# Eight-core macaron transformer block: natural-layout halves placed by DMA, folded output projection, unscaled ternary input, queues planned backward

## The chip, the cores and the metric

The kernel runs on the eight cores of one Trainium2 chip. Each core does four of the 32 sequences with its own copy of all weights; no core waits for another. The metric is the device time in microseconds of the slowest core. The engines are TensorE (PE; its weight loads are listed as PEld), VectorE (DVE), ScalarE (ACT), GpSimd (POOL) and SyncE (SP), which issues nearly all DMAs.

## The reference

A sequence is 256 tokens of 128 channels in fp32. Six residual layers follow each other; LN is a layer norm without weights.

```python
x = x + 0.5 * ffn0(LN(x))      # token-shift mix, sigmoid gate, squared relu, W_r, W_k, W_v
x = x + attn0(LN(x))           # softmax(q k^T / sqrt(8)) v over 128-wide heads joined, swapaxes + reshape, w_proj, b_proj
x = x + 0.5 * ffn0(LN(x))
x = x + 0.5 * ffn1(LN(x))      # out = LN(x) @ (ternary(W) * alpha).T + bias
x = x + attn1(LN(x))           # 16 heads of 64: qkv = x @ W_qkv + b; k += sinusoid; softmax; out @ W_out + b_out
x = x + 0.5 * ffn1(LN(x))
```

`ternary(W)` is 1, -1 or 0 by a threshold of 0.7 times the mean absolute weight. In attn0 the output is transposed and reshaped as a 256x128 block before `w_proj`.

## The kernel before, in words

The first five steps (ffn, attn0, ffn, ternary, and the norm of attn1, called "split") are run as four chains, one for each sequence (batch). Each layer is a list of steps with an engine and an estimated duration (`LN_PLAN`, `BIAS_PLAN`, `PLAN`, `APART`, `SHARED`). The layer norm is DVE statistics and moments (`ln_stats`, `ln_moments`), POOL's `ln_deviation` (two instructions), DVE's `ln_normalise`, and two PE transposes (`turn_tokens`, L409); the next layer starts from the updated `x`.

attn1 is a software pipeline over 32 pairs (`Pair`: eight pairs of heads in each of four batches). Queries and keys are projected by three fp32r matmuls each, with every operand split into a high and a low part (L1061 to L1063). DVE adds bias and positions to the keys ("sums", L1335). ACT makes the high parts ("split keys", L1256; "split queries", L1264) and DVE and POOL the low parts ("rest of queries", L1322; "rest of keys", L1351). Each of these four is two instructions of 64 partitions, one for each head of the pair, because each half is written into its own place in `qk_parts` [128, 2, 4, 8, 256], with eight slots of pairs. SP copies the high halves to the other 64 partitions with two DMAs ("place again", L1381). PE then computes the scores for the row maxima (L1079), DVE reduces (L1283), PE turns the maxima (L1085), ACT copies them (L1244), and SP puts them as a row into `q_rest` with two DMAs ("place maxima", L1388), so that the score matmuls (L1100, L1101) subtract them. ACT takes the exponentials (L1218). PE weighs the values (`weigh`, L1116): four matmuls a head with 96 columns, 64 values and ones that sum the weights; each appears as two records. DVE divides both heads (`norm`, L1272, L1275) into `o1`.

One PSUM bank (`MISC`) serves the rest in the order of `MISC_USES`: the values of a batch in four parts (L1163 to L1165, copied by ACT at L1230), four turns of four transposes of the outputs (L1172, copied at L1235), the output projection (`output`, L1122, 16 matmuls a batch), and the last layer: turn, ternary projection (L1191), update (L1311), store (L1395). For the last batch the output is done in pieces (`LAST_OUTPUT`). Ahead of the last ternary turn stand 25 dummy transposes (`KEEP_WARM`, L1186).

The order on each engine is made before the kernel is built by a list scheduler: `could_begin` and `part_ready` give the modelled start of each chain's next step, the engine with the soonest start takes the step that `order` ranks first among those within a slack (`STAGE`, `RANK`, `LEAD`). All queues are in order. Where the model sees PE idle before the first maxima, it adds dummy transposes (`WARM_GAP`, `WARM_SHARE`, L1034).

## Time and profile before

| | |
|---|---|
| time, median of 3 runs | 245.05 us (244.35 to 245.2) |
| the profiled execution's own time | 244.05 us |
| its span on the slowest core (cores 239.9 to 241.4) | 241.4 us |
| busy PE / PEld | 228.9 / 216.0 us (95% / 89%) |
| busy DVE / ACT / POOL | 160.4 / 151.2 / 89.4 us |
| DMA moved, mean rate | 12.91 MB, 53 GB/s |
| chain that ended last | PE 87%, issue 4%, ACT 3%, POOL 2%, DVE 2% |

Busy times are the union of an engine's instructions on the slowest core. Matmuls overlap their neighbours, so the time from one start to the next (the pitch) tells what a matmul costs in a run; a mean duration includes its way through the array.

### The profile page before, as it was taken

To read this page: it belongs to the slowest core of one execution; us is meant where nothing else is said; L and a number is where in the kernel's file an instruction comes from. 1 tells how busy PE (TensorE), PEld (TensorE's weight loads), DVE (VectorE), ACT (ScalarE), POOL (GpSimd) and SP (SyncE) were. 2 spreads that over 40 slices of the span, in tenths; PEclk is the share of its full clock that TensorE was granted. 3 is DMA by queue.
4 is the path that set the end of the run, shared out by engine and by line. 5 is a ranking of instruction groups with operands and counts; after the bars stand their busy time and mean duration, and the time that the engine had idled before them with its cause. 6 is when DMAs were issued, how large, how long until landed. Compare 5 with 4: busy or idle time off the path is not lost.

```text
span 241.4 us, 6841 instructions; the slowest of 8 cores (239.9 to 241.4 us)
## 1 busy us (share of the span) xinstructions
PE 228.9 (95%) x1798; PEld 216.0 (89%) x1798; DVE 160.4 (66%) x429; ACT 151.2 (63%) x354; POOL 89.4 (37%) x143
## 2 busy tenths in 40 slices
PE   6899999898899999999999999999999999999983
PEld 6688798778789999999999999999999999999972
DVE  4667478679998875869757766665876666654131
ACT  5355782589885778686657787763887786334200
POOL 3474247646765322345323323322333322220002
PEclk9799999999999999999999999999999999999999
DMA  4871000013221312111320222221032321100000
GB/s 123 185 231 46 1 3 1 1 46 87 58 57 40 74 44 51 44 47 44 72 63 18 65 53 68 70 68 44 5 87 48 90 67 44 47 2 0 25 0 22
DMA packets 13771, 12.91 MB, mean 53 GB/s; under 512 B 1646, under 2 KB 13608, under 8 KB 13608
## 3 DMA queue, kind: packets, MB, share of 16 engines
q1 hardware_dynamic: 13588, 12.42, 20.9%
q8 instruction: 16, 0.26, 0.4%
q14 instruction: 19, 0.16, 0.2%
q10 hardware_dynamic: 148, 0.07, 0.1%
HBM read 3.49 MB, written 0.52 MB: 17 GB/s over the span
## 4 chain that ended last, share of the span: by engine, by line
PE 87%; issue 4%; ACT 3%; POOL 2%; DVE 2%; POOLq 0%; DVEq 0%; ACTq 0%
PE bank L1116 24%; PE bank L1100 7%; PE bank L1101 6%; PE bank L1079 6%; PE bank L1122 6%; PE bank L1172 3%; PE bank L1061 3%; PE bank L1062 3%; PE bank L1063 3%; PE bank L1034 2%; PE bank L409 2%; PE bank L457 2%; PE bank L451 2%; PE bank L458 2%; PE bank L463 2%
## 5 line engine op out<-in xcount | busy, mean ns | idle before, releaser
L1351 POOL TENSOR_TENSOR qk_parts<-k_sum,qk_parts 64x256 fp32r<-64x256 f32 x64 | 46.7, 730 | 72.8 <-ACT qk_parts L1256 67.6
L1116 PE MATMUL bank<-v,p 128*128 128x96 f32 x512 | 64.7, 274 | 0.1
L1116 PEld LDWEIGHTS bank<-v,p 128*128 128x128 f32 x512 | 61.5, 191 | 1.7 <-issue 0.9
L1283 DVE TENSOR_REDUCE nm<-bank 128x2 f32<-128x512 f32 x64 | 44.0, 688 | 24.5 <-PE bank L1079 24.0
L1218 ACT ACTIVATE p<-bank 128x512 f32<-128x512 f32 x64 | 35.8, 595 | 19.3 <-PE bank L1101 18.4
L1100 PE MATMUL bank<-qk_parts 128*128 128x256 f32 x128 | 34.4, 298 | 0.1
L1264 ACT ACTIVATE qk_parts<-bank,bqkv 64x256 fp32r<-64x256 f32 x64 | 30.0, 469 | 5.1 <-PE bank L1063 2.9
L1101 PE MATMUL bank<-qk_parts 128*128 128x256 f32 x128 | 32.3, 281 | 0.0
L1322 DVE SCALAR_TENSOR_TENSOR qk_parts<-bank,bqkv,qk_parts 64x256 fp32r<-64x256 f32 x64 | 30.6, 479 | 1.7 <-ACT qk_parts L1264 0.6
L1079 PE MATMUL bank<-qk_parts 128*128 128x256 f32 x128 | 28.9, 307 | 0.1
L1256 ACT CAST qk_parts<-k_sum 64x256 fp32r<-64x256 f32 x64 | 25.9, 404 | 2.6 <-DVE k_sum L1335 1.1
L389 POOL TENSOR_SCALAR var_eps<-moments 128x2 f32<-128x2 f32 x24 | 5.6, 232 | 55.1 <-DVE moments L384 54.6
L1100 PEld LDWEIGHTS bank<-qk_parts 128*128 128x128 f32 x128 | 24.2, 189 | 1.4 <-issue 0.5
L1101 PEld LDWEIGHTS bank<-qk_parts 128*128 128x128 f32 x128 | 24.3, 190 | 0.2
L1079 PEld LDWEIGHTS bank<-qk_parts 128*128 128x128 f32 x128 | 20.0, 190 | 1.0 <-issue 0.4
L396 DVE TENSOR_SCALAR xn<-x,moments,rstd 128x128 f32<-128x128 f32 x48 | 16.4, 383 | 6.4 <-POOL rstd L391 6.2
L1061 PE MATMUL bank<-x_hi,wqk_hi 128*128 128x256 f32 x64 | 19.2, 300 | 0.4 <-DVE k_sum L1335 0.4
L1335 DVE SCALAR_TENSOR_TENSOR k_sum<-bank,bqkv,pos 128x256 f32<-128x256 f32 x32 | 15.4, 480 | 5.9 <-PE bank L1063 5.6
L391 POOL TENSOR_TENSOR rstd<-var_eps,minus_half 128x2 f32<-128x2 f32 x24 | 17.0, 710 | 3.6
L1062 PE MATMUL bank<-x_lo,wqk_hi 128*128 128x256 f32 x64 | 18.0, 281 | 0.0
L1063 PE MATMUL bank<-x_hi,wqk_lo 128*128 128x256 f32 x64 | 17.9, 280 | 0.0
L1244 ACT CAST m_rows<-bank 4x128 fp32r<-4x128 f32 x32 | 8.1, 254 | 15.3 <-PE bank L1085 14.7
(137 smaller groups left out, 416.7 us busy)
## 6 DMA issues: line engine op xcount, KB each, us to landing
qk_parts<-qk_parts SPq DMA_DIRECT2D x64, 128.0 KB, 2.5
outputs<-in_L_attn_W_qkv SPq DMA_DIRECT2D x1, 1536.0 KB, 12.7
qk_parts<-m_rows SPq DMA_DIRECT2D x64, 1.0 KB
wout<-in_L_attn_W_out SPq DMA_DIRECT2D x1, 512.0 KB
out<-x SPq DMA_DIRECT2D x4, 128.0 KB, 1.9
x<-in_x SPq DMA_DIRECT2D x1, 384.0 KB, 5.3
w_raw<-in_L_attn_w_qkv SPq DMA_DIRECT2D x1, 192.0 KB, 4.4
x<-in_x SPq DMA_DIRECT2D x1, 128.0 KB, 2.1
```

What stands on the lines that cost most here:

```text
L1061: eng.matmul(out, wqk_hi[:, z, cols], x_hi[:, t.b, :], start=True, stop=False)
L1062: eng.matmul(out, wqk_hi[:, z, cols], x_lo[:, t.b, :], start=False, stop=False)
L1079: mm = eng.matmul(halves(MAX_BANK, S)[:, j, :], q_twice[:, par, t.pr, j * P:(j + 1) * P], k_parts[:, par, t.pr, :], start=True, stop=True)
L1100: eng.matmul(out, k_parts[:, par, t.pr, keys], q_twice[:, par, t.pr, :], start=True, stop=False)
L1101: mm = eng.matmul(out, k_ones[:, par, t.pr, keys], q_rest[:, par, t.pr, :], start=False, stop=True)
L1116: mm = eng.matmul(o_pair()[:, par, j, :], p1[:, t.slot, par, c, j * P:(j + 1) * P], v1[:, c, 2 * t.pr + par, :], start=(c == 0), stop=(c = ...
L1218: eng.activation(p1[:, t.slot, par, :, :], halves(S_BANK[par], S), ACT.Exp, scale=ATTN1_SCALE).then_inc(q["exp_ready"], 1)
L1256: eng.copy(k_ones[r, par, t.pr, :], k_sum[r, t.slot, :]).then_inc(q["k_hi_ready"], 1)
L1264: eng.activation(q_twice[r, par, t.pr, :], banks[Q_BANK][r, 0:S], ACT.Identity, bias=bqk[r, 0, t.pr:t.pr + 1]).then_inc(q["q_hi_ready"], 1)
L1283: eng.tensor_reduce(nm1[:, t.slot, par * J:(par + 1) * J], halves(MAX_BANK, S), AX_X, ALU.max, negate=True).then_inc(q["max_ready"], 1)
L1322: eng.scalar_tensor_tensor(out=q_rest[r, par, t.pr, :], in0=banks[Q_BANK][r, 0:S], scalar=bqk[r, 0, t.pr:t.pr + 1], in1=q_twice[r, par, t. ...
L1351: eng.tensor_tensor(k_parts[r, par, t.pr, :], k_sum[r, t.slot, :], k_ones[r, par, t.pr, :].bitcast(F32), ALU.subtract).then_inc(q["k_lo_re ...
```

## The change

Halves: the four parts of a pair's queries and keys are made by one instruction each, on all 128 partitions, into `halves_of` [128, 2, 4, 256]. SP then issues two DMAs "cross" (high parts to the other head's partitions, as "place again" did) and two DMAs "place" (all four parts, 64 partitions each) into `qk_parts`, which has four slots now; a crossing or placement waits for the scores four pairs back, and a split waits until the halves of two pairs back have landed. Row maxima wait for all four DMAs.

Folded projection: W_v and W_out of each head become one 128x128 matrix, made and split in the setup (`vo_*`, through bank 3). Values are 128 wide in eight parts a batch, and `weigh` has 129 columns with one column of ones. There are no output turns and no output projection. DVE divides the even head and adds it to `x`; for the odd head ACT divides, POOL adds up `odd_sum`, and DVE adds that with the last pair. For the first eight pairs both heads share one bank, from then on each has its own.

Ternary layers: the ternary weight loses its mean over the inputs, so the unscaled `x` is turned and projected, and the result is scaled by `rstd` in the update. attn0 weighs with probabilities against scaled projection weights ("share", "mix"), which leaves out its turned probabilities, its division and its projection step.

Planner: durations, hops between engines and stage numbers are new; the plan is made four times, each time ranked by the latest starts worked out backward from the plan before, and the best by its modelled end is kept.

```diff
-G = 2
+G = 4
-VW = 96
+VW = C + 1
-WARM_GAP, WARM_SHARE = 0.109, 0.409
+WARM_GAP, WARM_SHARE = 0.374, 0.02
+PLANS, REPLAN_SLACK = 4, 0.25
+SLOTS = 4
...
-        qk_parts = sb("qk_parts", [P, 2, 4, PAIRS, S], F32R)
+        qk_parts = sb("qk_parts", [P, 2, 4, SLOTS, S], F32R)
+        halves_of = sb("halves_of", [P, 2, 4, S], F32R)
...
+        def vo_turn_pe(half):
...
+                for i in range(HALF_PAIRS):
+                    at = 2 * HD + (half * HALF_PAIRS + i) * P
+                    mm = pe.transpose(banks[VO_BANK][:, i * P:(i + 1) * P], w1_raw[:, at:at + P], ident[:, :])
+        def vo_pe(i):
...
+                if i:
+                    pe.wait_ge(u["vo_lo"], i)
+                for k in range(HALF_PAIRS):
+                    mm = pe.matmul(banks[VO_BANK][:, k * P:(k + 1) * P], wvT[r, half * HALF_PAIRS + k, :],
+                                   wout[r, half * HALF_PAIRS + k, :], start=True, stop=True)
...
-                ("pe", "turn probs", 0.43), ("act", "turned probs", 0.48), ("dve", "denominators", 0.1, SIDE),
-                ("pe", "weigh", 0.85), ("act", "divide", 0.32), ("pe", "project", 0.43), ("dve", "update", 0.34))
+                ("dve", "share 0", 0.52, SIDE), ("act", "exp 1", 0.68), ("dve", "share 1", 0.52), ("pe", "mix", 0.9),
+                ("act", "mixed", 0.59), ("pe", "weigh", 0.86), ("dve", "update", 0.42))
...
+        def tern_update(dve, q, s, y):
+            dve.wait_ge(q["y_ready"], s + 1)
+            dve.wait_ge(q["rstd"], s + 1)
+            dve.wait_ge(q["bias_added"], s + 1)
+            for j in range(J):
+                dve.scalar_tensor_tensor(out=x[:, s, j, :], in0=y[:, j, :], scalar=rstd[:, s, j:j + 1],
+                                         in1=x[:, s, j, :], op0=ALU.mult, op1=ALU.add).then_inc(q["updated"], 1)
...
-            PLAN = LN_PLAN + BIAS_PLAN + (("act", "turned", 0.27), ("pe", "project", 0.43), ("dve", "update", 0.34))
+            PLAN = (("pe", "turn", 0.22, SIDE), ("dve", "stats", 0.57), ("act", "turned", 0.38, SIDE),
+                    ("pool", "bias", 0.74, SIDE), ("dve", "moments", 0.34), ("pe", "project", 0.45, SIDE),
+                    ("pool", "deviation", 1.05), ("dve", "update", 0.7))
...
-        MISC_USES = [(0, 0, "output", 2, 2), (0, 1, "turn", 0, 1), (1, 1, "values", 0, 0), (2, 0, "turn", 1, 1),
...
+        MISC_USES = [(0, 1, "values", 7, 1)] + [(1 + k, 1, "values", k, 0) for k in range(5)] + [
+            (6, 0, "tern turn", 0, 1), (6, 1, "values", 5, 0), (7, 0, "tern project", 0, 1), (7, 1, "values", 6, 0)]
...
-                 ("pool", "rest of keys"), ("pool", "deviation", "bias"),
-                 ("sp", "place again"), ("sp", "place maxima"), ("sp", "store")]
+                 ("pool", "rest of keys"), ("pool", "add odd"), ("pool", "bias", "deviation"),
+                 ("sp", "cross"), ("sp", "place"), ("sp", "place maxima"), ("sp", "store")]
...
+        best, first = None, order
+        for _ in range(PLANS):
+            end, starts = latest(plan(first))
+            if best is None or end < best[0]:
+                best = end, {name: list(steps) for name, steps in chain_steps.items()}
+            first = lambda s, starts=starts: starts[s, place[s]]
...
+            def divide_odd(t):
...
+                for j in range(J):
+                    eng.activation(o_odd[:, k % 2, j, :], o_head(t, 1)[:, j, 0:C], ACT.Copy,
+                                   scale=rden1[:, t.slot, 1, j:j + 1]).then_inc(q["odd_divided"], 1)
...
+            def divide(t, par):
...
+                eng.reciprocal(rden1[:, t.slot, par, :], o_head(t, par)[:, :, C]).then_inc(q["rden_ready"], 1)
...
+                for j in range(J):
+                    eng.scalar_tensor_tensor(out=x[:, t.b, j, :], in0=o_head(t, par)[:, j, 0:C],
+                                             scalar=rden1[:, t.slot, par, j:j + 1], in1=x[:, t.b, j, :],
+                                             op0=ALU.mult, op1=ALU.add).then_inc(q["x_added"], 1)
...
+                if name == "cross":
...
+                    eng.wait_ge(q["q_hi_ready"], t.n + 1)
+                    eng.wait_ge(q["k_hi_ready"], t.n + 1)
+                    wait(eng, q["scores_ready"], 2 * (t.n - SLOTS + 1))
                     for par in range(2):
                         r, o = HALF[par], HALF[1 - par]
+                        eng.dma_start(qk_parts[o, par, 0:3:2, t.at, :].bitcast(F32),
+                                      halves_of[r, t.slot, 0:2, :].bitcast(F32)).then_inc(crossed[t.at], 16)
+                elif name == "place":
+                    eng.wait_ge(q["q_lo_ready"], t.n + 1)
+                    eng.wait_ge(q["k_lo_ready"], t.n + 1)
...
+                    for par in range(2):
+                        r = HALF[par]
+                        eng.dma_start(qk_parts[r, par, :, t.at, :].bitcast(F32),
+                                      halves_of[r, t.slot, :, :].bitcast(F32)).then_inc(placed[t.at], 16)
```

## Rows read from the trace of the kernel before

**Rows 1.** The page, busy tenths in 40 slices of the span: PE and its granted clock.

```profile
PE   6899999898899999999999999999999999999983
...
PEclk9799999999999999999999999999999999999999
```

**Rows 2.** Windows: busy us (instructions) of PE, PEld, DVE, ACT, POOL; clock, DMA share, GB/s.

```profile
50.00:60.00 10.00, 8.81 (x62) 7.74 (x61) 9.22 (x23) 8.88 (x24) 5.93 (x9) 1.00 0.33 79
60.00:70.00 10.00, 9.04 (x58) 7.57 (x58) 9.72 (x30) 8.00 (x22) 7.51 (x13) 1.00 0.23 55
...
150.00:160.00 10.00, 10.00 (x84) 9.72 (x83) 6.87 (x15) 8.23 (x19) 3.14 (x5) 1.00 0.26 62
```

**Rows 3.** Chain that ended last, tail: start us, us, what.

```profile
227.88 1.76 PE bank L1116 x16
...
234.99 0.23 POOL var_eps L389
...
235.35 0.72 POOL rstd L391
...
236.66 0.57 PE bank L409 x2
...
238.80 0.42 DVE x L1311
```

**Rows 4.** The same chain, whole span, its longest pieces.

```profile
143.68 0.44 PE bank L1191 x4
...
164.35 1.76 PE bank L1116 x16
166.22 1.79 PE bank L1122 x16
...
171.02 0.44 PE bank L1172 x4
...
184.43 0.44 PE bank L1191 x4
```

**Rows 5.** The same chain from 40 to 75 us.

```profile
48.23 0.24 PE bank L1163
...
61.88 0.74 POOL qk_parts L1351
...
62.76 0.73 POOL qk_parts L1351
```

**Rows 6.** The page, groups of instructions: count | busy us, mean ns | idle before, releaser.

```profile
L1351 POOL TENSOR_TENSOR qk_parts<-k_sum,qk_parts 64x256 fp32r<-64x256 f32 x64 | 46.7, 730 | 72.8 <-ACT qk_parts L1256 67.6
...
L1264 ACT ACTIVATE qk_parts<-bank,bqkv 64x256 fp32r<-64x256 f32 x64 | 30.0, 469 | 5.1 <-PE bank L1063 2.9
...
L1256 ACT CAST qk_parts<-k_sum 64x256 fp32r<-64x256 f32 x64 | 25.9, 404 | 2.6 <-DVE k_sum L1335 1.1
```

**Rows 7.** Timeline of the tail: start us, us, engine, line, operation [idle before].

```profile
229.82 0.18 DVE L1272 RECIPROCAL rden<-bank 128x4 f32<-128x4 f32 x1 [3.96 <-PE bank L1116]
...
233.41 0.29 DVE L1291 TENSOR_TENSOR x<-x,bank 128x128 f32<-128x128 f32 x1 [2.81 <-PE bank L1122]
...
233.59 2.89 PE L1186 MATMUL bank<-ident 128*128 128x128 f32 x25
...
236.92 0.72 POOL L402 TENSOR_TENSOR x<-x,btern_b 128x256 f32<-128x256 f32 x1 [0.85 <-DVE xn L396]
```

**Rows 8.** Lines of PE over the span: count | busy us, mean ns | idle.

```profile
L1034 PE MATMUL bank<-ident 128*128 128x128 f32 x57 | 10.1, 277 | 0.0
```

**Rows 9.** Timeline of SP, 140 to 170 us: first start, us to the last issue's end.

```profile
140.18 1.29 SPq L1388 DMA_DIRECT2D qk_parts<-m_rows  x2
141.62 1.47 SPq L1381 DMA_DIRECT2D qk_parts<-qk_parts  x2
```

**Rows 10.** Source line 1381, the crossing: issue ns min/median/max, then landing.

```profile
L1381 SPq DMA_DIRECT2D qk_parts<-qk_parts x64: 590/646/1097, 49.8 to 206.8; - x64
...
DMA to landing us min/median/max: 2.4/2.5/3.9
```

More of the change, by code:

```diff
@@ L772, in misc_before @@
             return None
-        def last_normed(t):
-            if PAIRS - 1 in (last_output(t, 0) or ()):
-                return NB - 1
-            use = misc_use(t, 0)
-            return use[2] if use and use[:2] == ("output", OUT_LAST) else None
-        STAGE = {"keys": 0, "queries": 0, "sums": 0, "split keys": 0, "split queries": 0, "rest of keys": 0,
-                 "rest of queries": 1, "place again": 1, "maxima 0": 3, "maxima 1": 3, "turn maxima": 3,
-                 "turned maxima": 3, "place maxima": 3, "scores 0": 5, "scores 1": 5, "exp 0": 5, "exp 1": 5,
-                 "weigh even": 5, "weigh odd": 6, "norm": 6}
@@ new lines, in macaron_kernel @@
+        PART_US = {("pe", "maxima"): 0.236, ("pe", "weigh"): 0.9, ("pe", "scores"): 0.475, ("pe", "keys"): 0.354,
+                   ("pe", "queries"): 0.354, ("pe", "turn"): 0.11,
+                   ("act", "exp"): 0.59, ("act", "turned"): 0.27, ("act", "split"): 0.45, ("act", "misc"): 0.59,
+                   ("dve", "rest"): 0.48, ("dve", "maxima"): 0.69, ("dve", "even"): 0.9, ("dve", "odd"): 0.15, ("act", "divide"): 0.6, ("pool", "add"): 0.75,
+                   ("dve", "finish"): 0.91, ("dve", "sums"): 0.48,
+                   ("dve", "tern"): 0.7,
+                   ("pool", "rest"): 0.75, ("pool", "deviation"): 1.05, ("pool", "bias"): 0.75, ("sp", "place"): 1.0, ("sp", "cross"): 1.0,
@@ L835, in misc_freed, with b_at @@
             if before is None:
[L836 to L839 removed]
+                return layer_end(VO, VO_GROUPS) + HOPS["dve"]
+            return misc_done("dve" if before[0] == "tern project" else "act", before)
+        def b_at(b):
+            return (b + 1) * PAIRS + FINISH_AT
@@ L841, in misc_ready @@
         def misc_ready(engine, t, place):
[L842 to L848 removed]
+            what, part, b = misc_use(t, place)
@@ L849, in misc_ready @@
             if engine == "act" and what == "values" and b > 0:
-                return max(misc_done("pe", use), done("pe", "weigh odd", (b - 1) * PAIRS + (part // J + 1) * PG - 1))
-            if engine == "dve" and what == "tern project":
-                return max(misc_done("pe", use), done("pool", "bias", t.n - 1))
+                return max(misc_done("pe", (what, part, b)), done("pe", "weigh odd", (b - 1) * PAIRS + (part // J + 1) * PG - 1))
+            if engine == "dve":
+                return max(misc_done("pe", (what, part, b)), done("pool", "bias", b_at(b)), done("pool", "deviation", b_at(b)))
@@ L927, in macaron_kernel @@
-        ATTN0_W, TERN_W, SPLITS, BIASES, ZEROS = range(NB, NB + 5)
+                free_at = odd_done(n - 1) if apart(t) else done("dve", "even", n)
+                if n == APART_FROM:
+                    free_at = max(free_at, *(layer_end(s, END) + HOPS["dve"] for s in range(NB)))
+                return max(done("act", "exp 1", n), free_at)
+            if name == "even":
+                return done("pe", "weigh even", n)
+            if name == "odd" and on_dve(t, 1):
+                return max(done("pe", "weigh odd", n), done("pool", "add odd", n - 1))
@@ L937, in macaron_kernel @@
+        LOOP = NB + 7
         CHAINS = LOOP + len(PARTS)
@@ L975, in could_begin @@
                 return NEVER
-            hop = 0.0 if last[s] is None else CHAIN if last[s] == engine else HOP
+            if 0 < s < NB:
+                noted.append((("step", s - 1, layer, step), 0.0))
+            if last[s] is not None:
+                noted.append((("main", s), HOPS[last[s]]))
+            hop = 0.0 if last[s] is None else HOPS[last[s]]
             begin = max(free[engine], ready[s] + hop)
@@ new lines, in latest @@
+        def latest(tasks):
+            end = max(begin + us for begin, us, *_ in tasks)
+            taken, need, starts = {name: [] for name in chain_steps}, [end] * len(tasks), {}
+            for i in sorted(range(len(tasks)), key=lambda i: -tasks[i][0] - tasks[i][1]):
+                begin, us, engine, name, needs = tasks[i]
+                stop = need[i]
+                for k, (other, until) in enumerate(taken[engine]):
+                    if until <= stop - us:
+                        break
+                    stop = min(stop, other)
+                else:
+                    k = len(taken[engine])
+                taken[engine].insert(k, (stop - us, stop))
+                starts[name] = stop - us
+                for earlier, lag in needs:
+                    need[earlier] = min(need[earlier], starts[name] - lag)
+            return end, starts
```

792 lines of the change are left out of this document (397 added, 395 removed).

## The prediction

> **What bounds the kernel now.** I read the busy slices first [rows 1]: PE is at nine tenths or more from the fifth slice to the end but a few, and the granted clock is at its upper level (2.4 GHz) from about 20 us on. A busy PE isn't yet a full one, because matmul ends are modelled, so I turned to the weight loads in the windows [rows 2]: PEld is busy 9.72 us of 10 in the middle, but 7.74 and 7.57 at 50 to 70 us, where DVE and ACT stand at 8.0 to 9.7. So there are three stages: a front (to about 70 us) in which PE waits for other engines, a loop (70 to 229 us) in which PE is full, and a tail (from 229.64 us) that is a chain through all engines [rows 3]. In the loop the chain in order of time is PE runs without a gap [rows 4]; there, time is PE work. The last ternary projections of batches 0 and 1 start 40.75 us apart (143.68 and 184.43 [rows 4]), so eight pairs take 40.75 and one pair 5.09 us.
>
> **The loop: PE work taken out and put in.** Prices are pitches of unbroken runs. (1) The output projection goes: 128 records, 16 in 1.79 us [rows 4], so 0.112 each. Of these 20 come after the last weighing (12 and 8 in the tail), 108 before it: 108 x 0.112 = -12.1. (2) The turns of the outputs go: 16 runs of four at 0.44 [rows 4], one of them in the tail: 15 x 0.44 = -6.6. (3) Values double, from 4 to 8 parts a batch: 16 more parts of three matmuls at 0.24 [rows 5] = +11.5. (4) Weighing widens from 96 to 129 columns. Its pitch is 1.76/16 = 0.110 at 96 columns, and the output matmuls, at 128 columns, have 0.112 [rows 4]: the weight load sets it, not the columns. 512 x 0.002 = +1.0, with 0 and +2 as ends. Together: -6.2, or about 0.28 less for a pair in the steady part (0.45 + 0.22 - 0.36 - 0.03): 4.81 us a pair.
>
> Does another engine become the bound at 4.81? ACT is the next, 8.23 of 10 [rows 2]. A pair loses one of two halves each of the query split (469 ns) and the key split (404 ns) [rows 6], trades half an output turn for half a values copy, and gains two scaled copies of 128 columns, which I bound by one half split each: at most 0.94 in 7 pairs of 8, so between -0.9 and nothing. POOL loses one 730 ns half [rows 6] and gains the odd sum, bounded by the 128x256 bias addition, 0.72 [rows 7]: level. DVE gains and loses one such instruction each. None is near.
>
> **The front.** (5) From 50 to 70 us the weight loads fall short of the middle's by 2.0 and 2.15 us [rows 2], 4.1 in all. The chain there runs through the twin half instructions, for example two key remainders on POOL of 0.74 and 0.73 in a row [rows 5]; one 128-partition instruction takes their place at the price of one half. I take -3; ends 0 and -4.1. What is late next is PE itself, or DVE (9.72 of 10 [rows 2]). (6) The fold of W_v and W_out is new: 8 transposes (0.11) and 16 matmuls of two records (0.112), 0.9 + 3.6 = 4.5 us of PE, with six ACT copies and four DVE subtractions, in a serial chain through one bank. Cover: the 57 dummy transposes [rows 8], 57 x 0.11 = 6.3 us, which the new gap settings nearly abolish. It must end before the first weighing. I take +1; ends 0 and +4.5 (no cover). Nor does the loss of the dummies lower the clock, I think: at 60 to 70 us there is no dummy left to speak of, 58 matmul records stand against 84 in the middle, and the clock is 1.00 [rows 2]. (7) Attention 0 drops divide and project from each chain and gains scaled weights; PE work is level (16 transposes, 16 project and 32 weigh records become 32 and 16 of double length). The ternary layer no longer waits for its normalisation (0.6) and turns while statistics run. A shorter chain helps only where PE isn't full; I take -1, ends -3 and +1 (a worse order of the queues).
>
> **The tail.** Last weighing ends at 229.64 (227.88 + 1.76), last update at 239.22 (238.80 + 0.42) [rows 3]. (8) New, from the same end: reciprocal as now (229.82 [rows 7]), then two scaled additions of 0.29 [rows 7], x complete at 230.7. But the 25 dummy transposes stand ahead of the last ternary turn on PE's queue: 25 x 0.11 = 2.7, to 232.4, and the turn with its way out 0.57 [rows 3], to 232.95. POOL's queue has bias ahead of deviation, and bias now waits for that turn: 0.1 + 0.72 [rows 7] to 233.8, then the deviation: 1.1 (var_eps at 234.99 in the old tail, rstd's end 236.07 [rows 3]), to 234.95. Copy and projection take 1.57 from the turn's end (237.23 to 238.80 [rows 3]) and are ready at 234.5. Update: two of 0.29, end at 235.6 in place of 239.22: -3.6. Ends: -6 if something else covers the dummies, -2 if the bias waits longer.
>
> **DMA and its queue.** (9) This is what the trace doesn't show. A pair's copies on SP's queue go from four to six: two crossings and two row placements now (1.29 for two rows, 1.47 for two crossings [rows 9]), and two placements of four halves more. From row issue to crossing issue there pass 1.44 us (140.18 to 141.62 [rows 9]), so the waits cost 0.15 a group: 1.44 + 1.62 + 1.62 = 4.68 us for a pair if a placement costs what a crossing does. That is 97% of 4.81. Behind each waiting placement are queued the next pair's rows, for which PE's scores wait. Bytes go from 256 to 768 KB a pair. Now 62 GB/s make a share of 0.26 [rows 2], so 238 GB/s would be all, and 768 KB take 3.3 us of 4.81. The Trainium skill (DMA: Bandwidth & Descriptors, Specifications) gives a ceiling of 435 GB/s, by which an estimate would be 1.8 us; the row shows shares that rise faster than that, and I go by the row. Landing (2.5 now, at most 3.9 [rows 10]) becomes longer, and the ring of four slots lets a crossing go only after the scores four pairs back; the old kernel had eight. I take +2 for stalls; ends 0 and +8.
>
> **Sum.** -12.1 - 6.6 + 11.5 + 1.0 - 3 + 1 - 1 - 3.6 + 2 = -10.8. The profiled execution took 244.05 (span 241.4, 2.65 around it): 233.3. It lies 1.0 below the median of the runs, 245.05; I add 0.7 and say 234.0. Terms 4 to 9 give the likeliest case a range of its own, 229 to 238.
>
> **Rivals.** (A) SP's queue or the four slots set the pace, mildly. Only the steady part counts, 24 pairs or so: each 0.1 us above 4.81 costs 2.4. With 4.9 to 5.2 a pair: 237 to 243. For: 97% without any stall in a queue in strict order. Against: the issue hardly depends on what is copied (0.65 for a row, 0.73 for 128 runs [rows 9]). 0.18. (B) The same mechanism beyond its point: the gain of 11 is gone at 11/24 = 0.46 above 4.81, that is 5.27 a pair, 0.1 more for each of the six issues than supposed. If placements cost like the dearest crossing (1.10 [rows 10]), the pair takes 4.68 + 2 x 0.37 = 5.4 and the time is 248. 0.08. (C) Weighing goes with its columns: 512 x 0.110 x 33/96 = +19 in place of +1: 252. The Trainium skill (TensorE: Matmul & The Clock Gate, Step-by-step, FILL) has throughput as purely N cycles. By that rule it would be so; the rows with 96 and 128 columns at one pitch [rows 4] speak against it. 0.02. (D) The front gains more, since all of the 4.1 at 50 to 70 us and most of the fillers before it are there to be had: 225 to 229. 0.09. (E) The changed queues give back what the work saves, by orders that don't fit; nothing is measurable: 245. 0.03. Forecast: 0.60.
>
> **How the numbers follow.** About 0.5% (1.2 us) is what a measurement here can tell from no change. Faster: 0.60 + 0.09 + 0.17 of A = 0.86; within: 0.04; slower: B, C = 0.10. The range leaves out D's lower part and B and C: 228 to 243.
>
> **What would show it.** Right: no output matmul or output turn; 8 weighings in about 0.9 us; batches about 38.5 us apart; PEld near 9.7 through the loop; SP issues of about 0.7; last update 6 us after the last weighing, with the 25 dummies and then bias, deviation in between. Wrong: PE idle in the loop before maxima (waiting for placements) or before scores (rows queued behind placements); placements of 1 us on SP; a pair over 5.2 us; weighings of 8 above 1.1; a clock below 1.00 at 20 to 60 us, where the dummies were.

## The result and the profile after

The changed kernel takes 259.21 us (median of 4, 257.76 to 261.12) against 245.12 (244.35 to 245.64): 1.058 times as long, interval 1.051 to 1.066. The forecast of 234.0 was wrong in sign. The profiled execution took 259.65 us with a span of 257.8, 16.4 more than before. Executions in which one die ran slower at a lower clock, or that lie over 1.5% above the fastest of their kernel, are left out of the times here and below.

The page of the changed kernel, busy tenths of PE, its clock and the shares of the chain that ended last (beside [rows 1]):

```profile
PE   6789689798797989799899989999998999996993
...
PEclk9999999999999999999999999999999999998899
...
SPq 34%; PE 30%; DMA 20%; issue 8%; ACT 4%; POOL 1%; DVE 1%; ACTq 0%; DVEq 0%; POOLq 0%
```

The chain, once runs of PE [rows 4], is now first of all SP's queue and DMA landings. The windows (columns as in [rows 2]) show PE short of work in the first and full neither there nor in the middle:

```profile
60.00:70.00 10.00, 6.99 (x36) 5.33 (x37) 5.10 (x16) 4.28 (x11) 3.08 (x6) 1.00 0.96 196
150.00:160.00 10.00, 9.22 (x71) 8.58 (x71) 5.91 (x16) 6.10 (x16) 2.49 (x4) 1.00 0.66 157
```

No weight-load sum reaches the 9.72 of [rows 2], while the DMA share went from 0.26 to 0.66. To see where the time went I cut both traces at the first key projection and at the first matmul of the even weighing of pairs 0, 8, 16, 24 and 31 (PE's timeline). The slowest cores, in us; the last line is the median of the eight cores of the changed kernel, to which the runs below are held:

| | to first keys | to pair 0 | pairs 0-8 | 8-16 | 16-24 | 24-31 | 31 to end | span |
|---|---|---|---|---|---|---|---|---|
| before | 47.3 | 24.6 | 39.5 | 41.7 | 41.0 | 33.7 | 13.7 | 241.4 |
| after | 54.4 | 21.0 | 55.9 | 38.8 | 42.9 | 34.5 | 10.2 | 257.8 |
| after, median core | 52.0 | 20.9 | 57.0 | 38.9 | 42.8 | 32.6 | 10.2 | 255.6 |

All of the loss lies ahead of pair 8. The slowest core is 3.5 us later at the first weighing and loses 16.4 more in eight pairs; the median core is 1.0 later and loses 17.5. From pair 8 to 31 the slowest cores take 116.4 before and 116.2 after, 5.06 a pair (the sum of the median core's stretches is 114.3), and the end gives back 3.5.

Not all of that is waiting. By count times pitch, an estimate, the matmuls that stand between the first weighing and pair 8's make 46.5 us of work, where it was 37.8. TensorE now does there attention 0 of one sequence (some 3.5 us), five more parts of values (3.5) and more of pair 8's scores, so 8.7 of the 16.4 is work that stands in this stretch now.

The tail came as forecast. Its chain (start us, us, what; beside [rows 3]):

```profile
249.69 2.73 PE bank L1287 x25
...
252.84 0.73 POOL x L469
...
253.78 0.23 POOL var_eps L457
...
254.15 0.72 POOL rstd L459
...
255.03 0.35 DVE x L704
```

The last weighing ends at 249.69; dummies, turn, bias, deviation and the two updates of 0.35 and 0.26 follow in the order foretold, and the last ends 5.95 us later (forecast 5.96). Weighing kept its pitch with 129 columns, too: one piece of the chain is sixteen matmuls in 1.78 us, 0.111 each, where [rows 4] had 1.76 at 96:

```profile
131.41 1.78 PE bank L1254 x16
```

What holds the first pairs shows well in core 5, at pair 1's even weighing. ACT's timeline, then PE's (start us, us, what, [idle before <- releaser]):

```profile
79.62 0.40 ACT L1365 CAST halves_of<-k_sum 128x256 fp32r<-128x256 f32 x1 [3.15 <-DMA qk_parts<-halves_of]
79.93 0.47 ACT L1371 ACTIVATE halves_of<-bank,bqkv 128x256 fp32r<-128x256 f32 x1
80.30 0.59 ACT L1328 ACTIVATE w_raw<-bank 128x512 f32<-128x512 f32 x1
80.78 0.63 ACT L1348 ACTIVATE o_odd<-bank,rden 128x128 f32<-128x128 f32 x2
```

```profile
78.64 0.40 PE L1212 MATMUL bank<-qk_parts 128*128 128x256 f32 x2
81.55 2.04 PE L1254 MATMUL bank<-v,w_raw 128*128 128x129 f32 x8 [2.51 <-ACT o_odd L1348]
```

The split of the keys writes into `halves_of`, which has two slots, so it waits 3.15 us until the placement of two pairs earlier has landed (median landing 4.0 us, 2.5 for a crossing). ACT's queue is in order: the exponential and pair 0's odd divide stand behind it, and PE, which weighs both heads into one bank up to pair 8, waits for that divide, 2.51 us. The eight matmuls then take 2.04 us; cores without the fall below take 1.13 for the same ones. The windows of the same core (columns as in [rows 2]) say why:

```profile
78.00:80.00 2.00, 1.04 (x7) 0.75 (x5) 0.00 (x0) 0.38 (x2) 0.00 (x0) 1.00 0.50 118
80.00:82.00 2.00, 0.45 (x2) 0.48 (x3) 1.47 (x3) 1.88 (x6) 1.69 (x4) 0.89 0.80 170
82.00:84.00 2.00, 2.00 (x11) 1.92 (x10) 1.09 (x3) 0.06 (x1) 0.63 (x1) 0.50 0.34 107
84.00:86.00 2.00, 2.00 (x16) 2.00 (x15) 0.86 (x3) 1.30 (x4) 0.00 (x0) 0.75 0.00 1
```

The granted clock went from 1.00 to 0.50 (1.2 GHz) after PE had been idle for most of 79 to 81.5 us, and came back at about 85. Cores 1, 3, 5 and 7 waited 2.39 to 2.80 us at this place, fell, and take 58.0 to 59.7 us for pairs 0 to 8; cores 0, 2, 4 and 6 waited 1.29 to 1.42, did not fall, and take 55.5 to 55.9. Such a wait is not always followed by a fall, though: core 0 of the run with six ring slots below waited 2.78 us at the same place (its weighing starts at 86.78) and kept 1.00.

In the steady part SP never rests (its timeline, three groups of two issues a pair: crossings, placements, rows of maxima; [rows 9] has the rows and crossings of before; below it the chain of 135 to 205 us by line):

```profile
149.80 1.37 SPq L1480 DMA_DIRECT2D qk_parts<-halves_of  x2
151.36 1.27 SPq L1490 DMA_DIRECT2D qk_parts<-halves_of  x2
152.72 1.95 SPq L1496 DMA_DIRECT2D qk_parts<-m_rows  x2
154.88 1.36 SPq L1480 DMA_DIRECT2D qk_parts<-halves_of  x2
```

```profile
by line: SPq L1496 27.2%; SPq L1480 24.3%; SPq L1490 20.5%; issue 10.3%; DMA qk_parts<-halves_of 5.9%; SPq L1503 1.6%; PE bank L1295 1.4%; PE bank L1212 1.4%; PE bank L1254 1.3%; PE bank L1233 1.1%; PE bank L1232 1.0%; SPq L67 0.6%; PE bank
```

A pair takes 5.08 us of SP (149.80 to 154.88). A placement is cheap to issue (0.6); what grew are the two rows behind it, from 1.29 [rows 9] to 1.95.

### The profile page after: what moved, and what is told of

It is laid out like the page before. It is cut to its first block, busy times and chain, and to the rows that moved or that the text cites. A ratio compares the mean times of both kernels' runs of the same rounds, so it can differ in the third digit from the quotient of the medians.

```text
span 257.8 us, 6696 instructions; the slowest of 8 cores (253.0 to 257.8 us)
## 1 busy us (share of the span) xinstructions
PE 226.5 (88%) x1621; PEld 205.6 (80%) x1621; DVE 156.3 (61%) x477; ACT 135.3 (52%) x343; POOL 79.5 (31%) x134
## 4 chain that ended last, share of the span: by engine, by line
SPq 34%; PE 30%; DMA 20%; issue 8%; ACT 4%; POOL 1%; DVE 1%; ACTq 0%; DVEq 0%; POOLq 0%
DMA qk_parts<-halves_of 12%; SPq L1480 11%; SPq L1496 10%; SPq L1490 9%; PE bank L1254 8%; DMA w_raw<-in_L_attn_W_qkv 7%; PE bank L1232 2%; PE bank L1233 2%; DMA qk_parts<-m_rows 2%; PE bank L1212 2%; PE bank L389 1%; PE bank L612 1%; PE bank L623 1%; PE bank L1287 1%; PE bank L518 1%
## 5 line engine op out<-in xcount | busy, mean ns | idle before, releaser
L1254 PE MATMUL bank<-v,w_raw 128*128 128x129 f32 x512 | 69.1, 279 | 3.3 <-ACT o_odd L1348 2.1
L1254 PEld LDWEIGHTS bank<-v,w_raw 128*128 128x128 f32 x512 | 64.2, 193 | 6.7 <-issue 5.0
L1438 POOL TENSOR_TENSOR halves_of<-k_sum,halves_of 128x256 fp32r<-128x256 f32 x32 | 23.5, 735 | 76.4 <-ACT halves_of L1365 71.7
L1328 ACT ACTIVATE w_raw<-bank 128x512 f32<-128x512 f32 x64 | 37.5, 595 | 16.3 <-PE bank L1233 15.9
L1456 POOL TENSOR_TENSOR odd_sum<-o_odd,odd_sum 128x256 f32<-128x256 f32 x24 | 17.5, 731 | 48.0 <-ACT o_odd L1348 48.0
L1393 DVE SCALAR_TENSOR_TENSOR x<-bank,rden,x 128x128 f32<-128x128 f32 x72 | 22.0, 346 | 6.5 <-DVE rden L1387 6.4
L1348 ACT ACTIVATE o_odd<-bank,rden 128x128 f32<-128x128 f32 x56 | 17.5, 364 | 14.5 <-DVE rden L1387 14.0
L1337 ACT COPY v<-bank 128x512 f32<-128x512 f32 x32 | 18.8, 587 | 7.2 <-PE bank L1282 7.1
L1371 ACT ACTIVATE halves_of<-bank,bqkv 128x256 fp32r<-128x256 f32 x32 | 15.1, 473 | 13.0 <-DMA qk_parts<-halves_of 8.7
L459 POOL TENSOR_TENSOR rstd<-var_eps,minus_half 128x2 f32<-128x2 f32 x24 | 17.5, 727 | 3.9 <-POOL var_eps L457 0.5
L1414 DVE SCALAR_TENSOR_TENSOR halves_of<-bank,bqkv,halves_of 128x256 fp32r<-128x256 f32 x32 | 15.3, 479 | 5.4 <-ACT halves_of L1371 5.4
## 6 DMA issues: line engine op xcount, KB each, us to landing
w_raw<-in_L_attn_W_qkv SPq DMA_DIRECT2D x1, 1536.0 KB, 17.5
```

The lines of the kernel that those rows point to most:

```text
L1254: mm = eng.matmul(o_head(t, par)[:, j, :], p1[:, t.slot, par, c, j * P:(j + 1) * P], v1[:, c, 2 * t.pr + par, :], start=(c == 0), stop=(c ...
L1328: eng.activation(p1[:, t.slot, par, :, :], halves(S_BANK[par], S), ACT.Exp, scale=ATTN1_SCALE).then_inc(q["exp_ready"], 1)
L1393: eng.scalar_tensor_tensor(out=x[:, t.b, j, :], in0=o_head(t, par)[:, j, 0:C], scalar=rden1[:, t.slot, par, j:j + 1], in1=x[:, t.b, j, :], ...
L1438: eng.tensor_tensor(k_lo[:, t.slot], k_sum[:, t.slot, :], k_hi[:, t.slot].bitcast(F32), ALU.subtract).then_inc(q["k_lo_ready"], 1)
```

## The experiments

Stretches are medians of the eight cores. Times are medians of the timed runs; the kernel before, timed again beside each group of runs, had medians of 244.2 to 245.5 us.

**Source slots, ring, SP's queue, placements undone.** The first run gives `halves_of` four slots.

```diff
-        halves_of = sb("halves_of", [P, 2, 4, S], F32R)
+        halves_of = sb("halves_of", [P, SLOTS, 4, S], F32R)
...
-                    wait_halves_placed(eng, t.back(2))
+                    wait_halves_placed(eng, t.back(SLOTS))
```

> The changed kernel with four slots instead of two in the buffer of the natural-layout halves, and not one instruction moved. Theory L (landing): in the first eight pairs ScalarE's splits stand in order behind placements that take 4.0 us to land, 25.5 us of waits in 22 places (L1365 16.8, L1371 8.7), with the odd divides, exponentials and copies queued behind them; with four slots the split of pair n waits for pair n-4, and these waits nearly go: pairs 0 to 8 fall from 7.0 us each to 5.0-6.0, 244 to 251 us in all. Theory R (ring): it is the four-slot ring of the operands, cross(n) right behind scores(n-4), that turns at its own pace, and SP's queue; then the splits' waits only move to SP and PE, and the time stays at 256 to 260.

252.38 us, ratio 1.030 (1.025 to 1.036), 6.8 less than the changed kernel. Pairs 0 to 8 take 51.0 us in every core, and 8 to 31 take 113.5. Pair 1's weighing waits 0.53 us in place of 1.3 to 2.8, and no core shows a lower clock at 80 to 90 us. ACT's waits for landings in pairs 0 to 8 are gone. In the changed kernel they are 12.0 us in nine places (core 2, 75 to 131 us: line <- what, us in total, times, longest):

```profile
ACT halves_of L1365 <- DMA qk_parts<-halves_of: 7.6, 5, 2.0
ACT halves_of L1371 <- DMA qk_parts<-halves_of: 4.4, 4, 2.0
```

Theory L holds: two slots cost 6.8 us. The 11.5 us by which the eight pairs still stand above the 39.5 of before are the 8.7 us of added work and 2.8 more.

The second run gives the ring `qk_parts` six slots.

```diff
-SLOTS = 4
+SLOTS = 6
```

> The changed kernel with six slots instead of four in the ring of the stacked operands (the natural halves stay at two slots), all queues in the same order. Theory R: crossings no longer wait for the scores of four pairs before, pairs 0 to 8 fall from 7.0 us to about 5.5 each, 245 to 250 us. Theory L: the splits still wait for landings two pairs back, so under 3 us are gained, 255 to 259 us.

Only one of its five executions counts (255.39; the others took 259.4 to 273.5), so the time decides nothing. In the profiled one pairs 0 to 8 take 56.2, 0.8 less, where theory R wanted 5.5 us a pair, 44 in all. The ring is not what holds the first pairs.

In the third the maxima's issues are taken off SP's queue and put on ACT's, right behind the copy there (the deletion on SP's side isn't shown):

```diff
                     eng.copy(m_rows[:, t.slot, :], ...).then_inc(q["mT_copied"], 1)
+                    eng.wait_ge(q["mT_copied"], t.n + 1)
+                    for par, row in ((0, D), (1, 0)):
+                        eng.dma_start(q_rest[row:row + 1, par, t.at, :]...).then_inc(m_placed[t.slot], 16)
```

> The changed kernel with the two issues of each pair that place the row maxima taken from SP's queue to ScalarE's, right behind the copy of the turned maxima; all else in the same order. Theory S (SP's queue paces the pairs after the eighth: 4.9 us of issue time in 5.03 us a pair, of which the maxima's two take 0.8 and 1.1): SP falls to 2.6 us a pair, pairs 8 to 31 go from 5.06 to about 4.8, -5 to -7 us, 252 to 254 us. Rival: ScalarE, with 2 x 0.6 us more a pair in an order that has exponentials behind it, becomes the late one, or the first eight pairs alone hold the time: 258 us or more.

260.52 us; 8 to 24 take 80.4 instead of 81.7. SP now waits for ACT, and ACT for its own issues (waits of 132 to 210 us, columns as above):

```profile
ACT halves_of L1377 <- issue: 19.1, 11, 2.3
```

```profile
SPq L1481 <- ACT halves_of L1377: 24.0, 13, 2.7
```

Two issues of rows took 1.67 us on ACT (153.59), with the queries' split behind them. The bound moved; this run doesn't decide theory S.

The fourth, the in-place kernel, undoes the placements: ring of eight slots, halves written in place as before.

```diff
-                    eng.copy(k_hi[:, t.slot], k_sum[:, t.slot, :]).then_inc(q["k_hi_ready"], 1)
+                    for par in range(2):
+                        r = HALF[par]
+                        eng.copy(k_ones[r, par, t.at, :], k_sum[r, t.slot, :]).then_inc(q["k_hi_ready"], 1)
...
-                elif name == "place":
```

> The changed kernel with its placements undone: the splits are written in place again, 64 partitions at a time (two instructions each on ScalarE, VectorE and GpSimd), only the crossings go by DMA, eight slots in the ring, and the plan's terms follow; fold, ternary layers, weighing, odd heads' divide and tail as in the changed kernel. If the placements are the loss (theories L, R and S together), the prediction's sum without its placement term comes out: 230 to 238 us. If the front (+3.5 us at the first weighing) or the shared bank of the first eight pairs is much of it, 240 us and above.

254.17 us, ratio 1.039 (1.034 to 1.043): 5 less than the changed kernel, but not the sum of the prediction. Pairs 0 to 8 fall to 49.3, 8 to 24 take 82.7 (81.7 in the changed kernel). So even without any placement the rest of the change is 9.9 us slower than the kernel before (244.31 beside it). Part of that is the clock (windows of its slowest core):

```profile
59.00:61.00 2.00, 1.61 (x8) 1.13 (x8) 1.84 (x8) 1.88 (x6) 1.52 (x3) 1.00 0.06 15
61.00:63.00 2.00, 0.67 (x3) 0.52 (x4) 1.55 (x6) 1.63 (x4) 1.49 (x4) 0.94 0.51 118
63.00:65.00 2.00, 1.66 (x5) 0.85 (x5) 1.59 (x4) 0.56 (x2) 1.59 (x3) 0.50 0.58 135
...
67.00:69.00 2.00, 2.00 (x10) 1.86 (x9) 1.70 (x3) 0.94 (x3) 1.26 (x2) 0.50 0.01 1
```

PE pauses at 61 to 63 us, works at 1.2 GHz until about 69, and all eight cores show it (0.66 to 0.76 over 60 to 70). From first keys to pair 0 this kernel takes 23.0 us, the four-slot one 19.4.

**The front.** Casts of W_qkv behind the first chain's exponentials again, in the finished queues:

```diff
+        for name, behind in (("act", (0, 1, "exp 1")), ("dve", (0, 1, "share 1"))):
+            steps = chain_steps[name]
+            until = [step[1:4] for step in steps].index(behind)
+            late = [step for step in steps[:until] if step[1] == SPLITS]
+            steps[:until + 1] = [step for step in steps[:until + 1] if step[1] != SPLITS] + late
```

> The changed kernel with one edit of two queues: the first two weight casts of W_qkv on ScalarE stand behind the first sequence's attention-0 exponentials again, as in the kernel before, with the matching remainders on VectorE. Theory F (front): in every core of the changed kernel the first cast starts when W_qkv lands (22.2 to 26.3 us) and the exponentials of the first chain wait behind it (23.7 to 27.4, against 20.3 to 21.8 before); moved, the exponentials start at 21 to 22, the first keys at 49 to 50 instead of 51 to 54.4, the cores agree within 2 us and the whole falls by 3 to 5 us, to 254 to 256. Rival: the first keys wait for the last remainder of W_qkv or for the fold, and stay where they are: 258 to 260.

258.84 us; the first keys come at 51.4, 0.6 earlier. Theory F falls but for that.

```diff
-                for k in range(HALF_PAIRS):
+                for k in [*range(HALF_PAIRS)] * 2:
                     mm = pe.matmul(banks[VO_BANK][:, k * P:(k + 1) * P], wvT[r, half * HALF_PAIRS + k, :],
```

> The changed kernel with the products of the fold (W_v by W_out, 32 matmuls of 0.112 us) done twice, the second time into the same place: 3.6 us more of TensorE's work ahead of the first weighing. The prediction's cover (idle TensorE time of the front, 16 us before the first keys) makes that worth 0 to 1 us. Rival: the products stand on the first chain's path, and the first keys come 2 to 3.6 us later, and the end with them.

263.50 us, 4.3 more for 3.6 us of work: first keys 54.7 (+2.7), the end of the median core +4.1. The fold isn't covered. The other way, on the four-slot kernel (`range(1)` in the same line):

> The four-slot kernel of the first run with 28 of the 32 products of the fold left out (one of each group stays; the folded weights are then not those of the reference): 3.1 us less of TensorE's work ahead of the first weighing. If the fold is on the first chain's path, as its doubling says (first keys 2.7 us later, end 4.1 us later), the first keys come 2.5 to 3 us earlier (median of the cores 52.1 to about 49.3) and the end 3 to 4 us earlier, 248 to 249.5. If only added work hurts and the fold as it stands is covered, under 1 us.

252.06 us with 28 of the 32 products left out (the folded weights are then not the reference's), no less than with the whole fold (252.38). The first keys do come 2.1 earlier (50.0) and pair 0 1.9 earlier, but pairs 8 to 16 take 0.7 and 24 to 31 1.2 more, cores 2 and 6 with a clock of 0.84 and 0.88 at 230 to 240 us. The fold is on the way to the first weighing, and the time won there is given back behind it.

**TensorE's work.** If PE is the bound of a stretch, work added there shows and work removed is gained. Four runs add eight dummy transposes ahead of the even weighing, 7.0 us in eight pairs (pairs 8 to 15 here; 24 to 31 and 0 to 7 in the others):

```diff
+                if par == 0 and 8 <= t.n < 16:
+                    for _ in range(8):
+                        eng.transpose(banks[o_bank(t, par)][:, 0:P], ident[:, :], ident[:, :])
```

> The changed kernel with eight dummy transposes (0.109 us each) ahead of the even weighing of pairs 8 to 15: 7.0 us more of TensorE's work in pairs 8 to 15, nothing else moved. Theory P: TensorE is the bound of these pairs (work 38.5 us of 38.8 in this stretch), so the weighing of pair 16 comes 5 to 7 us later and the whole is 5 to 7 us longer, 264 to 266. Theory S (SP's queue paces them): most of it is hidden, 0 to 2 us.

> The same eight dummy transposes in pairs 24 to 31 instead. Theory P: with the last sequence's output matmuls gone and no keys, queries or values of a next sequence to do, TensorE has 28 us of work in the 36 us of these pairs and is not their bound, so that 7.0 us more cost 0 to 2 us: the work that the change removes there was worth little. Rival: TensorE's work still sets them, and the end comes 5 to 7 us later, as in pairs 8 to 15.

> The in-place kernel of the fourth run with eight dummy transposes (0.109 us each) ahead of the even weighing of pairs 0 to 7, 7.0 us of TensorE's work. Theory W (work): without placements these eight pairs are bound by TensorE's own work, 46 to 47 us of the 49.3 us they take (the kernel before had 38.8 in 39.5), so most of the 7 us shows: pairs 0 to 8 take 54 to 56 us. Rival: something else holds them (chains, the shared bank, ScalarE's order), and they stay under 52.

> The changed kernel with the same eight dummy transposes in pairs 0 to 7. Theory L: there the splits' waits for landings hold the pairs (57.0 us for 46 to 47 us of work), TensorE has some 9 us idle in the stretch, and the 7 us are mostly hidden: 57 to 60 us. Rival: TensorE's idle time there is no slack that work can fill, and the pairs take 62 to 64.

| 7.0 us more in | stretch before and with it | shown of 7.0 | time, with the rise |
|---|---|---|---|
| changed kernel, pairs 0-7 | 57.0, 58.3 (pair 0's own ahead of it, +0.7) | 2.0 | 263.59, +4.4 |
| changed kernel, pairs 8-15 | 38.9, 42.6 (next eight -0.9) | 2.8 | 262.78, +3.6 |
| changed kernel, pairs 24-31 | 32.6, 34.6 (pair 24's own in the eight before, +0.9) | 2.9 | 262.13, +2.9 |
| in place, pairs 0-7 | 49.3, 54.0 (pair 0's own ahead of it, +0.7) | 5.4 | 261.37, +7.2 |

In the changed kernel part of the added work is hidden in each stretch, most in the first eight pairs; 2.9 to 4.4 us of it reach the time. Without placements 5.4 show in the stretch and all of it in the time. Two more runs take work away: two of the three value products are left out, 14.9 us; the values are then less exact.

```diff
-                    eng.matmul(out, hi, wvo_lo[:, heads, :]..., start=False, stop=False)
-                    eng.matmul(out, lo, wvo_hi[:, heads, :]..., start=False, stop=True).then_inc(q["v_ready"], 1)
```

> The in-place kernel of the fourth run with one of the three value products (high by high); high by low and low by high are left out, so the values are less exact. That is 64 matmuls of 0.233 us less, 14.9 us of TensorE's work, of which 4.2 us in pairs 0 to 8, 7.5 us in pairs 8 to 24, and 1.9 us ahead of the first weighing. Theory W (TensorE's work bounds these pairs without placements): pairs 0 to 8 fall from 49.3 to 45.5-47, pairs 8 to 24 from 82.7 to 76-79, pairs 24 to 31 stay, the whole falls by 6 to 10 us to 244-248. Rival (the five in-order queues and the pair's own chain pace it at some 5 us a pair whatever TensorE does): under 3 us.

> The same two value products left out of the changed kernel. Theory L (placements bound the first eight pairs): pairs 0 to 8 stay within 2 us of 57.0, although TensorE has 4.2 us less to do there; pairs 8 to 24 (81.7 us) fall by 2 to 4 us, and the whole by 3 to 6, to 253-256. Rival (TensorE's work is the bound in the changed kernel too): 8 to 12 us less, 247-251.

In place 250.44 us (3.7 less), pairs 0 to 8 at 48.2 and 8 to 24 at 81.4: 2.4 us of 11.7 come back. In the changed kernel 258.98 against 259.21, with 57.5 and 81.3: nothing, where 3 to 6 us were expected. My theory W falls as to removal. More work costs time, less work hardly saves any: the pairs stand at a second bound, right under PE's, at some 5.1 us a pair. What it is in the in-place kernel no run shows. PE's largest wait there, 135 to 205 us, is ahead of a pair's row maxima, for ACT's copy of the turned maxima of the pair before, and the kernel before has none in that stretch:

```profile
PE bank L1209 <- ACT m_rows L1345: 2.2, 4, 0.6
```

**The ternary part alone on the kernel before.** The turn takes `x`, the weights lose their mean over the inputs, and the update applies the deviation:

```diff
-                    turn_tokens(eng, t_f, b, halves(MISC))
+                        mm = eng.transpose(halves(MISC)[:, j, :], x[:, b, j, :], ident[:, :])
...
-                    eng.tensor_tensor(x[:, b], x[:, b], halves(MISC), ALU.add).then_inc(t_f["updated"], 1)
+                        eng.scalar_tensor_tensor(out=x[:, b, j, :], in0=halves(MISC)[:, j, :], scalar=rstd[:, b, j:j + 1],
+                                                 in1=x[:, b, j, :], op0=ALU.mult, op1=ALU.add).then_inc(t_f["updated"], 1)
```

> The kernel before with one part of the change alone: the last ternary layer without scaled input (weights with the mean over the inputs taken out, the raw x turned, 1/deviation applied at the update); halves, values, output matmuls and all else as before. Theory: this part is the tail's gain of the changed kernel as far as it does not come from the output matmuls: the deviation now runs beside the turn and the normalising step is gone, about 1.0 + 0.6 us and a hop less between the last update and the store, so the tail falls from 12.1 us to 9.5-10.5 and the whole by 1.5 to 2.5 us, 242 to 243.5. Rival: the tail's gain comes from the folded output projection alone, and this kernel stays within 0.5 us of the kernel before.

245.00 us, ratio 1.001 (0.998 to 1.004); the tail falls from 11.9 to 11.7. By difference the tail's gain comes from the output projection that is no longer there, as the rival has it. That isn't shown outright: in this run's chain the 25 dummies stand for 2.73 us ahead of the turn (235.05 to 237.78), where in the kernel before they ran beside the norm. So they may hide what the ternary part is worth. The folded projection was not run alone.

**The clock and the dummies.** Three runs: the front's dummies by the rule of the kernel before, on the four-slot kernel; the same with three more a pair in pairs 0, 1 and 24 to 31; and the front's dummies alone on the in-place kernel.

```diff
-WARM_GAP, WARM_SHARE = 0.374, 0.02
+WARM_GAP, WARM_SHARE = 0.109, 0.409
```

> The four-slot kernel of the first run with dummy transposes in the front's gaps again, by the rule of the kernel before (37 of them ahead of the first maxima). Theory K (clock): without them TensorE's granted clock falls in some cores in the front (0.84 at 20-50 us in the slowest core, first keys at 57.2 there against 50.7-53.0 in the other cores); with them no 10-us window between 20 and 60 us is under 0.95, the first keys of all cores come within 3 us, and the whole falls from 252.4 to 247-249. Rival: the late first keys are the late weight load alone, the dummies stand in the chains' way as the fold does (37 x 0.109 = 4.0 us), and the time is 252 or more.

> The same with three dummy transposes more ahead of the even weighing of pairs 0, 1 and 24 to 31 (0.33 us a pair). Theory K: no core shows a window under 0.95 at 220 to 240 us, and pairs 24 to 31 take 32.4 to 33.2 us in every core instead of 32.4 with 34.1 to 34.5 in one or two cores; the whole is within 1 us of the run before it. Rival: the dummies cost their 3 us and the time is 3 us over the run before it.

> The in-place kernel of the fourth run with the same dummies in the front's gaps. All its cores showed a clock of 0.66 at 60:70 us, two thirds of that window at half speed, some 3 us lost. Theory K: if the front's missing dummies are the reason, that window is 0.95 or more and the whole falls from 254.2 to 250-251.5. Rival: the pause that the clock follows (TensorE waiting at 59 to 65 us for the sums, the maxima and GpSimd's split of the keys) lies behind the first maxima, where no dummies stand, so the window stays at 0.66 and the time at 254.

253.95, 254.45 and 255.44 us: none is faster than its kernel without them, and the 1.3 to 2.1 us by which they lie above it are within the intervals. The fall at 60 to 70 us stays in all eight cores of the last (0.66 to 0.83). Only the dummies of the last eight pairs do what was expected of them: no core falls at 220 to 240 us, where four of the eight did in the run with the front's dummies alone (one did with no dummies at all). But pairs 24 to 31 take 33.9 us with them, 34.5 with the front's alone, and 32.4 with none. The missing dummies are not the cause.

**Crossings from POOL's queue**, on the four-slot kernel, behind the split of the keys:

```diff
                     rest_of_keys(eng, t)
+                    eng.wait_ge(q["q_hi_ready"], t.n + 1)
+                    wait(eng, q["scores_ready"], 2 * (t.n - SLOTS + 1))
+                    for par in range(2):
+                        eng.dma_start(qk_parts[o, par, 0:3:2, t.at, :]...).then_inc(crossed[t.at], 16)
```

> The four-slot kernel of the first run with the two crossings of each pair issued from GpSimd's queue, right behind its split of the keys, instead of SP's; SP keeps four issues a pair. Theory S: SP falls from about 5.0 us of issue a pair to 3.4-3.7, TensorE's own 4.8 become the bound, and pairs 8 to 24 fall from 81.1 us (5.07 a pair) to 77-79, the whole from 252.4 to 247-250. Rival 1: the pairs' pace is the coupling of all the in-order queues, and nothing is gained (81 us, 252). Rival 2: GpSimd's own issues are so long, or its queue holds the crossings back so far, that the pairs get slower: over 254.

271.62 us, ratio 1.113 (1.106 to 1.119): rival 2. POOL's queue stands for the ring (its waits, 135 to 205 us), and the adding of the odd heads stands behind it:

```profile
POOL qk_parts L1454 <- PE bank L1233: 26.8, 10, 6.4
```

Pairs 0 to 8 take 68.5, pairs 8 to 16 42.9 (39.3 with four slots), and a crossing's median landing is 4.0 us in place of 2.5. Pairs 16 to 24 take 39.6, the least of any kernel here (41.8 with four slots, 41.0 before), 4.95 a pair, and SP is no longer in the chain of 135 to 205 us; but pairs 8 to 24 together take 82.4, more than the 81.1 with four slots and the 77 to 79 that theory S expected. That speaks for theory S in the last eight of these pairs, if not cleanly; over all sixteen other waits take the gain back.

No version tried beats the kernel before.

## Why the prediction was wrong

**Term 9 failed, and is the largest.** I took +2 for stalls, between 0 and +8, and saw the four-slot ring. The two-slot source stands in the section on the change, but I put no time to it, nor to what ACT queues behind the wait for it; four source slots give 6.8 us back. SP's issue time was 0.2 too high for a group of placements and 0.66 too low for the two rows behind it, so that 4.68 became 5.03 to 5.08 and SP's issues 72% of the chain of the pairs after the eighth. That is rival A's pace, 4.9 to 5.2, and 24 x 0.25 = 6 us more than the forecast's 4.81. Rival B's direction was right for a reason that it didn't give: two placements took 1.27 to issue, not 2.2. My own sign for being wrong, PE waiting behind placements, is what the trace shows, by way of ACT.

**Terms 1 to 3 were right as work and wrong as time.** By pitch times count, dummies left out, TensorE has about 9 us more to do up to pair 8 and 13 less behind it (counted in the in-place kernel, whose TensorE instructions are the same). The 13 us less gave 3.5 in the tail and 1 to 2 in the pairs of the median core; the 9 us more are most of the loss. I had read "PE full" [rows 2] as "time is PE work" without asking what stands right under it, and summed the work without asking in which stretch it stands. Runs 16 and 17 show that taking work away saves next to nothing in these pairs, so -6.2 was about 0. These microseconds are not on top of SP's six: the in-place kernel, which has no placement, takes no less for pairs 8 to 24 (82.7 us, 5.17 a pair). What the second bound is stays open. That it is the coupling of in-order queues in the in-place kernel, and SP in the changed one, is what the chains suggest; only SP's part was tried.

**Term 6, the fold:** +1 with the dummies as cover was too little. Doubling it costs 4.1 to 4.3, leaving most of it out brings the first keys 2.1 earlier. I counted the dummies' time as cover, and these runs show next to none; that the gaps the dummies filled don't fit a chain with four serial groups is argued only. **Term 7** took -1 for shorter chains; the first keys are 4.7 later in the median core, some 2 to 3 of that the fold, 0.6 the casts, the rest open. **Term 5** has its number, and that is luck in part: from first keys to pair 0, 24.6 became 20.9 (forecast -3, at most -4.1). The price of one half held (735 ns where I took 730, 473 for 469), but the stretch also has 3.8 us less of TensorE's work, since attention 0 of the last sequence moved behind the first weighing; so the match doesn't show what the halves are worth.

**Term 8, the tail,** was right in its order and to 0.01 us of its chain, the latter partly by luck: the steps on the way end earlier than I worked out (the turn with its way out 2.95 us after the last weighing instead of 3.31, the bias 3.88 instead of 4.16), and the ones behind them take that back. The ternary layer alone gave 0.2, with the dummies on its chain. **Term 4** was right: 0.111 at 129 columns. The rule of the Trainium skill (TensorE: Matmul & The Clock Gate, Step-by-step, FILL), throughput purely N cycles, gave rival C, and the rows here don't agree: 0.110 us at 96 columns, 0.111 at 129, 0.112 at 128.

**The clock** kept 1.00 at 20 to 60 us in all eight cores of the profiled execution, as I said (in the four-slot kernel's three cores fell between 26.8 and 43.1 us), but not where PE newly waits. And the planner's four backward rounds changed nothing: with one round the program is instruction for instruction the same, since no later plan beat the first by the planner's own estimate (252.3 us, then 262.0, 262.6 and 264.0). The planner counted 1.0 us for each of SP's three groups, where 1.37, 1.27 and 1.95 were measured, so its orders were made for an SP of 3.0 us a pair. No run planned with the measured times: rival E, orders that don't fit, is open as far as that goes.

## What to carry to other kernels

Before counting saved work, ask what is right under the bound and test it: add work to a stretch and take some away; if only the first shows, the stretch stands on two bounds. When a DMA takes the place of compute instructions, ask how long a slot of its source is held. Here it was from the start of the first split to the landing of the later placement, 7.2 to 15.5 us in pairs 0 to 8 (median 10.1, core 2), about two pairs, though the landing itself takes 4.0; two slots left no room. Count slots by that time, and look at what else the waiting engine has in its queue. Work removed at the end did not pay here for work added ahead of pair 8.

## What was not expected of the hardware

- TensorE's granted clock fell to 0.50 (1.2 GHz) inside a busy loop after PE had stood still, for some 3.4 us in the changed kernel and 6.8 in the in-place one. In four cores of the changed kernel it followed a wait of 2.39 to 2.80 us: they waited some 1.0 to 1.5 us more than the four cores that kept 1.00, and took 2.1 to 4.2 longer for pairs 0 to 8. In core 2 it followed one of 1.86 us at 234 to 236 us (pairs 24 to 31 34.5 us; core 6, with a fall there too, 34.2; the others 32.4 to 32.9). But core 2 waited 1.92 us at 28.7 without a fall, and core 0 of the six-slot ring 2.78. Between 20 and 228 us no core of the kernel before shows a fall.
- SP's issue of the two rows takes 1.29 us where only crossings run [rows 9] and 1.95 in the steady part of the changed kernel, 0.1 us behind the placements' issue (152.72); in core 5, at 75.79, 0.56 us behind it, 1.29. On ACT's queue the two took 1.67. Why stays open.
- A placement of 256 KB between partitions lands in 4.0 us (median; 3.4 to 5.7), a crossing of 128 KB in 2.5.
